# Block 0 of a recommendation tower: all eleven small tables picked by matmul, none gathered, tables laid over 128 partitions

## The chip, the cores and the metric
The kernel runs on one core of a Trainium2 chip. The metric is the device time of one execution in microseconds. Engines are TensorE (PE), VectorE (DVE), ScalarE (ACT), GpSimd (POOL) and SyncE (SP), which only issues transfers here.

## The reference
For each of 2048 samples 27 rows of 128 floats are looked up in 27 tables. All pairs of the 27 rows are multiplied (351 dot products), 16 dense features are appended, and three layers follow.

```python
e = jnp.stack([tbl_0[ids[:, 0]], tbl_1[ids[:, 1]], ..., tbl_26[ids[:, 26]]], axis=1)
xactions = jnp.einsum('bfd,bgd->bfg', e, e)
z = xactions[:, _TRIL_I, _TRIL_J]                 # strictly lower triangle
h = jnp.concatenate([z, dense_ctx], axis=1)
h = jnp.maximum(h @ W_top1 + b_top1, 0.0)         # 367 -> 512
h = jnp.maximum(h @ W_top2 + b_top2, 0.0)         # 512 -> 256
y = h @ W_top3                                    # 256 -> 1
```

Ten tables have 1000 rows, eight have 1250, eight 12500, one 125000.

## The kernel before
The samples are worked in 8 blocks of 256, each of two halves of 128. A row of a table comes into the tile `emb_t` (feature on the partition, one column for each sample and table) in one of two ways.

**Gathered.** Sixteen tables are read by an indirect transfer that GpSimd issues (`gather`, L401), one for a table and a half: 128 rows of 512 bytes into `emb`. Four gathers make a group. PE turns a group (`turn`, L444: four transposes into `p_turn`), and ScalarE copies it to `emb_t` (`copy_turned`, L681). `emb` holds one block, so a gather of block b+1 waits until PE has turned the same group of block b.

**Picked.** Eleven tables (the ten of 1000 rows and one of 1250) lie in SBUF from the start, split into a high and a low part in a reduced format (`parts`, `large_parts`): row p·c+k of a table lies in partition p, chunk k. DVE compares the ids of the samples, spread over all partitions, with the row number of a chunk (`make`, L857) and so makes a one-hot tile; PE multiplies table chunk and one-hot (`pick`, L468), four matmuls of 256 columns a chunk: two tables, two parts. A bank holds two tables (32 matmuls, eight chunks); the last, sixth bank has the one large table (20 matmuls, ten chunks, one-hots 256 wide). One-hots have five buffers: DVE waits for PE before it overwrites one. In blocks 0 and 1 a compare is one run of 512 ids (256 in the last bank), in later ones three runs of 171 (`ids_of`).

The tables come in twelve pieces through five slots (`load_piece`, three in `work`, two in half 1 of `emb`). ScalarE makes the high part (`high_of_piece`, L666), DVE subtracts it for the low part (`low_of_piece`, L863), and `piece_split` counts these. ROWS is 125, and a piece is two transfers, 120 and 5 partitions.

**Block 0** picks only the first eight tables (four banks, `PBANKS_0`). The other three, `EXTRA`, are gathered for both halves (`gather` behind the sixteen of each half, into `emb` slots that are already turned), turned by `turn_extra` and copied by `copy_turned_extra`. GpSimd so issues 19 gathers for each half of block 0 and 16 for each half of the other seven blocks: 262. Ahead of half 1 it waits for `piece_split` 5, since two slots lie there.

With all 27 columns in place PE makes the gram matrices (`grams`, L490: 64 products of 27 columns for a unit, four units a block), ScalarE copies them, SP stores them to memory and loads the pairs back as `z` (`load_z`), and PE runs the layers (L497, L519, L536), one block later and two for the second layer.

The order on every engine is written out by hand: `first_step` (block 0, and the picks of block 1), `step(b)` for b = 1 to 6 (turns and grams of block b, picks of b+1, layers of b-1 and b-2) and `last_step`, `last_layers`. `step(1)` begins with `turn(1, 0, 0)`, `last_step` with `turn(7, 0, 0)`. In `last_step` DVE copies every second group of turns (L886), ScalarE the others, and `grams(7, 2)` needs all four groups of half 1.

Of the kernel before, what the change touches and what calls it, by code (L numbers as in the profile page):

```python
# [7 lines left out]
F = len(VOCAB)  # L8
# [5 lines left out]
P = 128  # L14
# [6 lines left out]
ROWS = 125  # L21
WIDE = 120
SMALL, LARGE = 1000 // ROWS, 1250 // ROWS
# [23 lines left out]

PBANKS_0 = 4
STEPS_0 = SMALL * PBANKS_0
EXTRA = PLACES[NG + 2 * PBANKS_0:]  # L50
TURNS_0 = TURNS + HALVES

# [48 lines left out]
def dlrm_tower(nc, ids_g, ids_p, tables, dense_t, w1_pairs, w1_dense, b1, w2, b2, w3, out):  # L101
# [6 lines left out]
    with ctx:  # L108
# [9 lines left out]
        idx = sb("idx", [P, BLOCKS, HALVES, NG + len(EXTRA)], i32)  # L118
# [40 lines left out]
        gathered_extra = [sem(f"gathered_extra{h}") for h in range(HALVES)]  # L159
# [41 lines left out]
        def chunk_no(b, w, c):  # L201

            return (STEPS_0 + (b - 1) * STEPS if b else 0) + FIRST[w] + c + 1
# [4 lines left out]
        def banks_copied(b, w):  # L208
            return (PBANKS_0 + (b - 1) * PBANKS if b else 0) + w + 1

        def last_bank(b):
            return PBANKS - 1 if b else PBANKS_0 - 1

        def turns_done(b, h, g):

            return (TURNS_0 + (b - 1) * TURNS + h * GROUPS if b else h * (GROUPS + 1)) + g + 1

        def last_turn(b, h):
            return turns_done(b, h, GROUPS - 1 if b else GROUPS)
# [50 lines left out]
        def _(sp):  # L270
# [6 lines left out]
            def load_piece(i):  # L277
# [79 lines left out]
            load_piece(9)  # L357
            load_piece(10)
            for i in range(W_PIECES):
                load_weight(i)  # L360
# [27 lines left out]
        def _(pool):  # L388
# [9 lines left out]
            def gather(b, h, place, slot, landed):  # L398
                f = PLACES[place]
                at = place if place < NG else NG + EXTRA.index(f)  # L400
                pool.indirect_dma_start(  # L401
                    emb[:, h, slot], None, tables[f], bass.IndirectOffsetOnAxis(idx[:, b, h, at:at + 1], 0),
                ).then_inc(landed, 16)
# [11 lines left out]
            pool.wait_ge(idx_in[1], 16)  # L415
            for b in range(1, BLOCKS):
                for h in range(HALVES):
                    for g in range(GROUPS):

                        pool.wait_ge(turned, last_turn(0, h) if b == 1 else turns_done(b - 1, h, g))  # L420
                        for n in range(g * GROUP, (g + 1) * GROUP):
                            gather(b, h, n, n, gathered[h][g])
# [7 lines left out]
        def _(pe):  # L430
# [16 lines left out]
            def turn_extra(h):  # L447
                pe.wait_ge(gathered_extra[h], 16 * len(EXTRA))
                r = last_turn(0, h)
                pe.wait_ge(turned_copied, r - 2)  # L450
                for k in range(len(EXTRA)):
                    last = pe.transpose(p_turn[r % 2][:, k * P:(k + 1) * P], emb[:, h, k], ident[:])
# [555 lines left out]
```

## Time and profile before

| | us |
|---|---|
| median of three runs | 381.95 |
| lowest, highest | 381.75, 383.94 |
| time of the profiled execution | 384.59 |
| its span | 382.8 |

The mean granted clock of TensorE in it is 0.951. In the profile L12 is line 12 of the kernel; "PEld" is TensorE's load of weights. A gather shows as DMA_INDIRECT on POOL; its duration is that of GpSimd's part, and the data land later. An idle stretch before an instruction is named with what ended it; "issue" means that nothing the profile shows did.

### The profile page before, as it was taken

The page shows a single profiled execution, that of the slowest core. Times are in us where ns is not written, and L with a number is a line of the kernel's source. Part 1 is how long each engine was busy: PE and PEld are TensorE (multiplying, and loading weights), DVE is VectorE, ACT ScalarE, POOL GpSimd, SP SyncE. Part 2 cuts the span into 40 slices and gives each one's busy share as a digit, 9 for nine tenths or more (in the row PEclk, how much of TensorE's full clock was granted, in tenths as well). Part 3 has the DMA queues.
Part 4 walks back from the last instruction along what each step waited for, and adds up shares of the span by engine and source line. Part 5 has one row for each costly group of instructions (what it writes and reads, how often), then busy time and mean ns, then how long its engine had stood idle before and what let it go on. Part 6 is the DMA issues. An engine that isn't in the chain of part 4 may idle for free.

```text
span 382.8 us, 14063 instructions
## 1 busy us (share of the span) xinstructions
PE 336.6 (88%) x6290; PEld 318.9 (83%) x6290; DVE 262.5 (69%) x471; ACT 151.8 (40%) x262; POOL 268.4 (70%) x274
## 2 busy tenths in 40 slices
PE   0677988789999999999999999999999999773786
PEld 0667878779899989899999999899999998652786
DVE  3798569499789787868878787888787873101111
ACT  2372353413553435434452355334634345212414
POOL 6888777777777777777777777777777777772110
PEclk9999998889999999999999999999999999865789
DMA  7995344426433643253335342354226211620310
GB/s 168 251 247 117 104 104 148 132 91 198 115 86 76 197 114 84 64 199 87 105 72 191 92 114 70 110 161 123 73 61 210 78 51 54 215 72 25 149 32 1
DMA packets 33925, 44.40 MB, mean 116 GB/s; under 512 B 19051, under 2 KB 25832, under 8 KB 33866
## 3 DMA queue, kind: packets, MB, share of 16 engines
q1 hardware_dynamic: 24314, 25.96, 23.7%
q0 software_dynamic: 8512, 17.31, 16.6%
q8 instruction: 49, 0.80, 0.8%
q10 hardware_dynamic: 1040, 0.24, 0.3%
q14 instruction: 10, 0.08, 0.1%
HBM read 32.99 MB, written 10.49 MB: 114 GB/s over the span
## 4 chain that ended last, share of the span: by engine, by line
PE 59%; POOL 13%; DVE 8%; issue 7%; DMA 6%; SPq 3%; ACT 3%; ACTq 0%
PE p_pick L468 31%; POOL emb L401 13%; PE p_gram L490 9%; PE p_mlp L497 7%; PE p_turn L444 5%; DVE onehot L857 4%; DMA work<-in_tbl 4%; PE p_mlp L519 4%; SPq L265 3%; DVE parts L863 3%; PE p_mlp L536 1%; DMA gram_dram<-work 1%; PE p_turn L519 1%; PE p_pick L497 1%; DMA emb<-in_tbl,idx 1%
## 5 line engine op out<-in xcount | busy, mean ns | idle before, releaser
L401 POOL DMA_INDIRECT emb<-in_tbl,idx x262 | 265.1, 1012 | 80.7 <-issue 77.4
L857 DVE TENSOR_SCALAR onehot<-ids_wide,row_no 125x513 fp32r<-125x513 uint16 (+3 forms) x382 | 224.8, 644 | 52.3 <-PE p_pick L468 48.3
L468 PE MATMUL p_pick<-onehot,parts 125*128 125x256 f32 x1248 | 173.7, 292 | 21.7 <-DVE parts L863 17.2
L468 PEld LDWEIGHTS p_pick<-onehot,parts 125*128 125x128 f32 x1248 | 159.0, 195 | 24.2 <-issue 15.7
L675 ACT ACTIVATE emb_t<-p_pick 128x512 f32<-128x512 f32 (+1 forms) x46 | 39.7, 862 | 82.0 <-PE p_pick L468 81.7
L490 PE MATMUL p_gram<-emb_t 128*27 128x27 f32 x4096 | 56.9, 198 | 7.7 <-issue 5.5
L490 PEld LDWEIGHTS p_gram<-emb_t 128*27 128x27 f32 x4096 | 47.8, 110 | 18.9 <-issue 10.3
L681 ACT ACTIVATE emb_t<-p_turn 128x512 f32<-128x512 f32 x60 | 43.6, 728 | 21.4 <-PE p_turn L444 21.4
L444 PE MATMUL p_turn<-ident,emb 128*128 128x128 f32 x256 | 40.9, 284 | 8.6 <-DMA emb<-in_tbl,idx 8.5
L700 ACT ACTIVATE work<-p_gram 128x432 f32<-128x432 f32 x32 | 16.9, 528 | 60.0 <-PE p_gram L490 56.1
L444 PEld LDWEIGHTS p_turn<-ident,emb 128*128 128x128 f32 x256 | 29.8, 145 | 10.4 <-DMA emb<-in_tbl,idx 9.8
L497 PE MATMUL p_mlp<-z_parts,w_parts 117*128 117x256 f32 (+2 forms) x252 | 36.0, 290 | 0.8 <-DVE z_parts L874 0.6
L497 PEld LDWEIGHTS p_mlp<-z_parts,w_parts 117*128 117x128 f32 (+2 forms) x252 | 33.1, 196 | 1.4 <-DVE z_parts L874 0.9
L880 DVE TENSOR_TENSOR hid_parts<-work,hid_parts 128x256 fp32r<-128x256 f32 x32 | 13.7, 428 | 16.7 <-ACT hid_parts L724 16.7
L519 PE MATMUL p_mlp<-hid_parts,w_parts 128*128 128x256 f32 x168 | 23.1, 288 | 1.5 <-DVE hid_parts L880 1.5
L721 ACT ACTIVATE work<-p_mlp,b_sb 128x256 f32<-128x256 f32 x28 | 13.3, 474 | 26.9 <-PE p_mlp L497 26.7
L468 PE MATMUL p_pick<-onehot,large_parts 125*128 125x256 f32 x140 | 21.3, 300 | 1.5 <-DVE onehot L857 1.5
L519 PEld LDWEIGHTS p_mlp<-hid_parts,w_parts 128*128 128x128 f32 x168 | 20.8, 189 | 1.7 <-DVE hid_parts L880 1.7
L886 DVE COPY emb_t<-p_turn 128x512 f32<-128x512 f32 x4 | 2.8, 704 | 26.5 <-PE p_turn L444 26.5
L468 PEld LDWEIGHTS p_pick<-onehot,large_parts 125*128 125x128 f32 x140 | 18.3, 198 | 1.8 <-issue 1.6
L724 ACT ACTIVATE hid_parts<-work 128x256 fp32r<-128x256 f32 x32 | 13.4, 417 | 1.0
L265 POOL DMA_DIRECT2D work<-gram_dram x4 | 2.4, 622 | 15.2 <-DMA gram_dram<-work 15.2
(39 smaller groups left out, 101.1 us busy)
## 6 DMA issues: line engine op xcount, KB each, us to landing
gram_dram<-work SPq DMA_DIRECT2D x8, 864.0 KB, 3.9
work<-in_tbl SPq DMA_DIRECT2D x9, 480.0 KB
emb<-in_tbl,idx POOLq DMA_INDIRECT x262, 3.4
ids_wide<-in_ids_p SPq DMA_DIRECT2D x30, 129.0 KB
gram_dram<-work SPq DMA_DIRECT2D x8, 416.0 KB, 5.0
work<-gram_dram SPq DMA_DIRECT2D x84, 29.2 KB
ids_wide<-in_ids_p SPq DMA_DIRECT2D x9, 128.2 KB
emb<-in_tbl SPq DMA_DIRECT2D x2, 480.0 KB
```

The costliest lines, as they stand in the source:

```text
L265: eng.dma_start(z[0:ZROWS, c, q * SPAN:(q + 1) * SPAN], pairs).then_inc(loaded, 16)
L401: pool.indirect_dma_start(emb[:, h, slot], None, tables[f], bass.IndirectOffsetOnAxis(idx[:, b, h, at:at + 1], 0),).then_inc(landed, 16)
L444: last = pe.transpose(p_turn[r % 2][:, k * P:(k + 1) * P], emb[:, h, g * GROUP + k], ident[:])
L468: last = pe.matmul(p_pick[w % 2][:, cols], rows, onehot[:, hot, cols], start=c == 0 and part == 0 and n == tables_of(w)[0], stop=c == CHUN ...
L490: last = pe.matmul(p_gram[v % 2][32 * q:32 * q + F, k * F:(k + 1) * F], e, e, start=True, stop=True)
L497: last = pe.matmul(bank[:, 0:BLOCK], w1_parts[0:ZK[c], wp, c, n * P:(n + 1) * P], z_parts[0:ZK[c], zp, c], start=c == 0 and wp == zp == 0, ...
L519: last = pe.matmul(bank[:, 0:BLOCK], w2_parts[:, wp, n, m * P:(m + 1) * P], hid1_parts[:, hp, n], start=n == 0 and wp == hp == 0, stop=n = ...
L675: act.activation(embeddings(b % 2, NG + n[0], len(n), 0, BLOCK), p_pick[w % 2][:, 0:width(w)].rearrange("p (n s) -> p s n", s=BLOCK), ACT. ...
L681: act.activation(embeddings(b % 2, g * GROUP, GROUP, h * P, P), p_turn[turns_done(b, h, g) % 2][:].rearrange("p (k s) -> p s k", k=GROUP), ...
L700: act.activation(columns, p_gram[v % 2][:, 0:FILL * F].rearrange("p (k f) -> p f k", f=F), ACT.Copy).then_inc(gram_copied, 1)
L857: dve.tensor_scalar(onehot[:, made % ONEHOTS, 0:runs * run], ids, row_no[0:ROWS, number:number + 1], None, ALU.is_equal)\
L880: dve.tensor_tensor(hid1_parts[:, 1, n], hid[:, n % 2], hid1_parts[:, 0, n].bitcast(f32), ALU.subtract).then_inc(hid1_split, 1)
```

## The change
All eleven tables are picked in block 0 too. `PBANKS_0`, `EXTRA`, `turn_extra`, `copy_turned_extra` and the six extra gathers are gone; `first_step` of each engine is written anew: SP loads pieces 8 to 11 and the ids of banks 4 and 5 of block 0 earlier, DVE and ACT split these pieces before block 1's picks, and PE interleaves grams of block 0 with picks of block 1. Tables are padded to a multiple of 128 rows ahead of the launch, lie in 128 partitions, and a piece is one transfer.

```diff
-ROWS = 125
-WIDE = 120
-SMALL, LARGE = 1000 // ROWS, 1250 // ROWS
+ROWS = P
+SMALL, LARGE = -(-1000 // ROWS), -(-1250 // ROWS)
...
-SLOT = [0, 1, 2, 3, 4, 0, 1, 2, 0, 0, 0, 1]
+SLOT = [0, 1, 2, 3, 4, 0, 1, 2, 0, 1, 2, 1]
...
-                sp.dma_start(slot(i)[0:WIDE], rows[0:WIDE, cols]).then_inc(piece_in[SLOT[i]], 16)
-                sp.dma_start(slot(i)[WIDE:ROWS], rows[WIDE:ROWS, cols]).then_inc(piece_in[SLOT[i]], 16)
+                sp.dma_start(slot(i), rows[:, cols]).then_inc(piece_in[SLOT[i]], 16)
...
             load_piece(6)
+            load_wide(0, 4)
             load_piece(7)
-            load_wide(1, 4)
-            load_wide(1, 5)
+            load_wide(0, 5)
+            load_piece(8)
+            load_piece(9)
             wide_ahead(1, 0)
             wide_ahead(1, 1)
-            load_piece(8)
+            load_piece(10)
             load_piece(11)
...
-            for h in range(HALVES):
-                if h == 1:
-
-                    pool.wait_ge(piece_split, 5)
-                for n in range(NG):
-                    gather(0, h, n, n, gathered[h][n // GROUP])
-                pool.wait_ge(turned, turns_done(0, h, 0))
-                for k in range(len(EXTRA)):
-                    gather(0, h, F - len(EXTRA) + k, k, gathered_extra[h])
...
-                for w in range(1, PBANKS_0):
+                for w in range(1, PBANKS - 1):
                     low_of_piece(2 * w)
                     make(0, w, early)
                     low_of_piece(2 * w + 1)
                     make(0, w, late)
-                make(1, 0, all_of[0])
-                low_of_piece(8)
-                make(1, 1, all_of[1])
-                low_of_piece(9)
-                make(1, 2, all_of[2])
                 low_of_piece(10)
                 low_of_piece(11)
-                make(1, 3, all_of[3])
+                make(0, 5, all_of[5])
+                make(1, 0, all_of[0])
+                make(1, 1, all_of[1])
                 low_of_weight(0)
                 low_of_weight(1)
```

GpSimd's order, from its first gather to the first of block 1 (x is a count; the wait in brackets is ahead of that row). Before:

```order
L401 DMA emb<-in_tbl,idx 128x128 [waits idx_in0]
L401 DMA emb<-in_tbl,idx 128x128 x15
L401 DMA emb<-in_tbl,idx 128x128 [waits turned]
L401 DMA emb<-in_tbl,idx 128x128 x2
L401 DMA emb<-in_tbl,idx 128x128 [waits piece_split]
L401 DMA emb<-in_tbl,idx 128x128 x15
L401 DMA emb<-in_tbl,idx 128x128 [waits turned]
L401 DMA emb<-in_tbl,idx 128x128 x2
L401 DMA emb<-in_tbl,idx 128x128 [waits turned,idx_in1]
```

The same place in the changed kernel:

```order
L390 DMA emb<-in_tbl,idx 128x128 [waits idx_in0]
L390 DMA emb<-in_tbl,idx 128x128 x15
L390 DMA emb<-in_tbl,idx 128x128 [waits piece_split]
L390 DMA emb<-in_tbl,idx 128x128 x15
L390 DMA emb<-in_tbl,idx 128x128 [waits turned,idx_in1]
```

The two threes of extra gathers and their waits are gone. TensorE's order in the first step, from the fourth group of transposes on; before (L468 picks, L444 turns, L452 extra turns, L490 grams):

```order
L444 MATMUL p_turn<-ident,emb 128x128 x4
L452 MATMUL p_turn<-ident,emb 128x128 x3
L490 MATMUL p_gram<-emb_t 27x27 x64
L468 MATMUL p_pick<-onehot,parts 128x256 x32
L490 MATMUL p_gram<-emb_t 27x27 x64
L468 MATMUL p_pick<-onehot,parts 128x256 x32
L444 MATMUL p_turn<-ident,emb 128x128 x8
L468 MATMUL p_pick<-onehot,parts 128x256 x32
L444 MATMUL p_turn<-ident,emb 128x128 x4
```

The changed kernel from the same place (L445 picks, L429 turns, L467 grams):

```order
L429 MATMUL p_turn<-ident,emb 128x128 x4
L445 MATMUL p_pick<-onehot,parts 128x256 x32
L429 MATMUL p_turn<-ident,emb 128x128 x4
L445 MATMUL p_pick<-onehot,large_parts 128x256 x20
L429 MATMUL p_turn<-ident,emb 128x128 x4
L445 MATMUL p_pick<-onehot,parts 128x256 x8
L467 MATMUL p_gram<-emb_t 27x27 x32
L445 MATMUL p_pick<-onehot,parts 128x256 x12
L467 MATMUL p_gram<-emb_t 27x27 x32
L445 MATMUL p_pick<-onehot,parts 128x256 x12
L429 MATMUL p_turn<-ident,emb 128x128 x4
L467 MATMUL p_gram<-emb_t 27x27 x32
```

Two banks of block 0 (32 and 20 matmuls) stand ahead of the first gram, and the grams are cut into halves between picks of block 1.

## Rows read from the trace of the kernel before

**Rows 1.** The page: busy us, share of the span, instructions
```profile
PE 336.6 (88%) x6290; PEld 318.9 (83%) x6290; DVE 262.5 (69%) x471; ACT 151.8 (40%) x262; POOL 268.4 (70%) x274
```
**Rows 2.** List of waits: engine, line, releaser; us in total, times, longest
```profile
POOL emb L401 <- issue: 77.4, 254, 0.3
...
PE p_turn L444 <- DMA emb<-in_tbl,idx: 8.5, 4, 4.4
...
POOL emb L401 <- PE p_turn L444: 2.1, 7, 0.3
```
**Rows 3.** Gathers in stretches: start:end, length, busy (count), clock, DMA share, GB/s
```profile
2.78:104.10 101.32, 79.99 (x71) 0.95 0.58 154
104.10:346.48 242.38, 184.17 (x192) 0.98 0.39 111
```
**Rows 4.** Timeline of GpSimd: start, duration, instruction, idle before and its releaser
```profile
29.04 2.00 POOL L401 DMA_INDIRECT emb<-in_tbl,idx  x1 [0.30 <-issue]
31.34 2.32 POOL L401 DMA_INDIRECT emb<-in_tbl,idx  x1 [0.30 <-issue]
...
346.48 0.94 POOL L401 DMA_INDIRECT emb<-in_tbl,idx  x1 [0.30 <-issue]
```
**Rows 5.** Timeline of TensorE in the last step
```profile
324.30 0.66 PE L444 MATMUL p_turn<-ident,emb 128*128 128x128 f32 x4
...
331.16 0.66 PE L444 MATMUL p_turn<-ident,emb 128*128 128x128 f32 x4 [1.20 <-DMA emb<-in_tbl,idx]
332.65 1.47 PE L490 MATMUL p_gram<-emb_t 128*27 128x27 f32 x67 [0.84 <-issue]
...
337.83 2.38 PE L444 MATMUL p_turn<-ident,emb 128*128 128x128 f32 x8
...
343.95 0.66 PE L444 MATMUL p_turn<-ident,emb 128*128 128x128 f32 x4 [1.85 <-DMA emb<-in_tbl,idx]
348.99 1.12 PE L444 MATMUL p_turn<-ident,emb 128*128 128x128 f32 x4 [4.38 <-DMA emb<-in_tbl,idx]
```
**Rows 6.** Timeline of VectorE: low parts of pieces 4, 6 and 7
```profile
22.67 1.21 DVE L863 TENSOR_TENSOR parts<-emb,parts 125x1024 fp32r<-125x1024 f32 x1
...
28.91 1.21 DVE L863 TENSOR_TENSOR parts<-work,parts 125x1024 fp32r<-125x1024 f32 x1
...
31.63 1.21 DVE L863 TENSOR_TENSOR parts<-work,parts 125x1024 fp32r<-125x1024 f32 x1
```
**Rows 7.** Timeline of TensorE in the first step
```profile
26.65 4.04 PE L468 MATMUL p_pick<-onehot,parts 125*128 125x256 f32 x32 [1.70 <-DVE parts L863]
...
32.90 4.09 PE L468 MATMUL p_pick<-onehot,parts 125*128 125x256 f32 x32 [1.76 <-DVE parts L863]
...
38.91 1.80 PE L490 MATMUL p_gram<-emb_t 128*27 128x27 f32 x128 [1.15 <-ACT emb_t L688]
...
46.20 3.97 PE L468 MATMUL p_pick<-onehot,parts 125*128 125x256 f32 x32
...
75.45 0.81 PE L444 MATMUL p_turn<-ident,emb 128*128 128x128 f32 x4
78.13 3.30 PE L468 MATMUL p_pick<-onehot,parts 125*128 125x256 f32 x16 [1.86 <-DVE onehot L857]
```
**Rows 8.** One stretch, gathers (POOL) and one-hots (DVE), columns as in rows 3
```profile
57.60:73.25 15.65, 12.30 (x12) 0.86 0.44 132
...
57.60:73.25 15.65, 10.48 (x26) 0.86 0.44 132
```
**Rows 9.** Groups by form: one-hots 512 and 256 wide; busy, mean ns
```profile
L857 DVE TENSOR_SCALAR onehot<-ids_wide,row_no 125x512 fp32r<-125x512 uint16 x72 | 33.0, 501 | 11.8 <-PE p_pick L468 8.0 <-DMA ids_wide<-in_ids_p 3.8
...
L857 DVE TENSOR_SCALAR onehot<-ids_wide,row_no 125x256 fp32r<-125x256 uint16 x10 | 3.4, 383 | 0.1
```
**Rows 10.** Chain that ended last: start, us, what (a piece on its way)
```profile
51.15 4.15 DMA work<-in_tbl
```
**Rows 11.** A stretch: PE, PEld, DVE, ACT, POOL busy (counts), clock, DMA, GB/s
```profile
350.00:355.00 5.00, 2.52 (x171) 2.29 (x174) 1.70 (x4) 0.53 (x1) 0.00 (x0) 0.50 0.01 3
```

More of the change, by code:

```diff
@@ L46 @@
 IDS_ALL = (PBANKS - 1) * IDS_WIDE + IDS_LAST
[L48 to L51, printed above, removed]
 QUADS = 4
@@ L201, in chunk_no @@
         def chunk_no(b, w, c):
-            return (STEPS_0 + (b - 1) * STEPS if b else 0) + FIRST[w] + c + 1
+            return b * STEPS + FIRST[w] + c + 1
         def all_chunks(b, w):
@@ L356, in _ @@
             wide_ahead(1, 3)
-            load_piece(9)
-            load_piece(10)
-            for i in range(W_PIECES):
+            load_weight(0)
+            load_weight(1)
+            wide_ahead(1, 4)
+            wide_ahead(1, 5)
+            for i in range(2, W_PIECES):
                 load_weight(i)
@@ L396, in _, with gather @@
                                pattern=[[-1, P]], channel_multiplier=1).then_inc(ident_made, 1)
-            def gather(b, h, place, slot, landed):
-                f = PLACES[place]
-                at = place if place < NG else NG + EXTRA.index(f)
+            def gather(b, h, n):
                 pool.indirect_dma_start(
-                    emb[:, h, slot], None, tables[f], bass.IndirectOffsetOnAxis(idx[:, b, h, at:at + 1], 0),
-                ).then_inc(landed, 16)
+                    emb[:, h, n], None, tables[PLACES[n]], bass.IndirectOffsetOnAxis(idx[:, b, h, n:n + 1], 0),
+                ).then_inc(gathered[h][n // GROUP], 16)
             pool.wait_ge(idx_in[0], 16)
-            for h in range(HALVES):
-                if h == 1:
-                    pool.wait_ge(piece_split, 5)
-                for n in range(NG):
-                    gather(0, h, n, n, gathered[h][n // GROUP])
-                pool.wait_ge(turned, turns_done(0, h, 0))
-                for k in range(len(EXTRA)):
-                    gather(0, h, F - len(EXTRA) + k, k, gathered_extra[h])
-            pool.wait_ge(idx_in[1], 16)
-            for b in range(1, BLOCKS):
+            for b in range(BLOCKS):
+                if b == 1:
+                    pool.wait_ge(idx_in[1], 16)
                 for h in range(HALVES):
+                    if b == 0 and h == 1:
+                        pool.wait_ge(piece_split, 5)
                     for g in range(GROUPS):
-                        pool.wait_ge(turned, last_turn(0, h) if b == 1 else turns_done(b - 1, h, g))
+                        if b > 0:
+                            pool.wait_ge(turned, turns_done(b - 1, h, g))
                         for n in range(g * GROUP, (g + 1) * GROUP):
-                            gather(b, h, n, n, gathered[h][g])
+                            gather(b, h, n)
             pool.wait_ge(z_split, LAST * ZCHUNKS)
@@ L445, in turn @@
                 last.then_inc(turned, 1)
[L447 to L452, printed above, removed]
-                last.then_inc(turned, 1)
             def pick(b, w, chunks=None):
                 chunks = range(CHUNKS[w]) if chunks is None else chunks
-                if b == (0 if w < PBANKS_0 else 1):
+                if b == 0:
                     pe.wait_ge(piece_split, 2 * w + 2)
@@ L543, in first_step @@
             def first_step():
-                for w in range(PBANKS_0):
+                for w in range(GROUPS):
                     pick(0, w)
                     turn(0, 0, w)
-                turn_extra(0)
-                grams(0, 0, all_of)
-                pick(1, 0)
-                grams(0, 1, all_of)
-                pick(1, 1)
+                pick(0, 4)
                 turn(0, 1, 0)
+                pick(0, 5)
                 turn(0, 1, 1)
+                pick(1, 0, range(0, 2))
+                grams(0, 0, fore)
+                pick(1, 0, range(2, 5))
+                grams(0, 0, hind)
+                pick(1, 0, range(5, SMALL))
+                turn(0, 1, 2)
+                grams(0, 1, fore)
+                pick(1, 1, early)
+                grams(0, 1, hind)
+                pick(1, 1, late)
+                turn(0, 1, 3)
                 pick(1, 2)
-                turn(0, 1, 2)
-                pick(1, 3)
-                turn(0, 1, 3)
+                pick(1, 3, early)
+                grams(0, 2, fore)
+                pick(1, 3, late)
                 pick(1, 4)
-                turn_extra(1)
-                pick(1, 5, range(0, 4))
-                grams(0, 2, fore)
-                pick(1, 5, range(4, LARGE))
                 grams(0, 2, hind)
+                pick(1, 5)
             def step(b):
@@ L994 @@
     }
-    laid |= {f"tbl_{f}": given[f"tbl_{f}"] for f in range(F)}
+    laid |= {f"tbl_{f}": given[f"tbl_{f}"] for f in GATHERED}
+    for f in PICKED:
+        laid[f"tbl_{f}"] = _np.pad(given[f"tbl_{f}"], ((0, -VOCAB[f] % ROWS), (0, 0)))
     arrays, ap = {}, {}
```

60 lines of the change are left out of this document (26 added, 34 removed).

## The prediction

> **What bounds the kernel now.** I began with the busy shares [rows 1]: TensorE (PE) 88%, VectorE (DVE) 69%, GpSimd (POOL) 70%. That would point to PE. The list of waits says otherwise [rows 2]. GpSimd has 254 gaps of 0.3 us that end in "issue", nothing released it, and its seven gaps put down to a PE transpose are 0.3 us each as well. So it never waits from its first gather on: it issues the next gather as soon as it can. PE does wait for it, 8.5 us in four places. The gathers' own rows [rows 3] give the pace. From the first at 2.78 us to the 71st at 104.10 us 70 steps take 101.32 us, 1.45 us each. From there to the last at 346.48 us 191 steps take 242.38 us, 1.27 us each, and an undisturbed one is 0.94 us behind a gap of 0.30, 1.25 us from start to start [rows 4]. PE's end of the program [rows 5] shows where the chain leaves GpSimd: PE idles 1.85 us before the transposes at 343.95 and 4.38 us before those at 348.99, both until a gather lands, and everything behind (two grams, three layers twice, the store) hangs on those. From the last gather's issue to the end of the 382.8 us span are 36.3 us. **The time is the number of gathers times their pace, plus what stretches them early on, plus this tail.** In steady state PE is nearly as full, so I have to ask whether it can follow a faster GpSimd.
>
> **Gathers removed.** The changed kernel has 256 instead of 262: 32 in block 0, not 38. None of its waits bites: the wait on the pieces ahead of half 1 asks for the fifth low part, which is split at 23.9 us [rows 6], and the 17th gather comes later than that (29.04 us before, [rows 4]). The waits on transposes have large room: gather 71, which overwrites what PE transposes at 75.45 us [rows 7], starts at 104.10 us, 28 us later. Six steps at 1.25 us: **-7.5 us**. Lower bound of the gain from this term: none of it can get lost on GpSimd's own queue, as nothing else is on it.
>
> **What stretches a gather.** The undisturbed gather is 0.94 us. At 29.04 us one takes 2.00 and at 31.34 us one takes 2.32 [rows 4], and beside them DVE runs the subtraction of a piece's low part, 28.91 to 30.12 and 31.63 to 32.84 us [rows 6]. Each gather ends 0.8 to 0.9 us after the subtraction does (31.04 and 33.66 us): it is held until DVE is through. All twelve subtractions remain, with 128 partitions for 125, same length. Four of them (pieces 8 to 11) move from 43 to 57 us forward to about 35 to 42 us, so their phase against the gathers changes. Bounds per subtraction are 0 and 1.38 us (2.32 less 0.94). The excess of the first 71 gathers is 101.32 - 70 x 1.25 = 13.8 us, mostly these twelve. I take no change, with +-1.5 us for new phases.
>
> The other user is the one-hot compare in block 0 and 1 (512 wide). In 57.60 to 73.25 us DVE does 26 of them and four weight subtractions, while 12 gather starts, 11 steps, take 15.65 us [rows 8]: 15.65 - 11 x 1.25 = 1.9 us of excess, at most 0.073 us a compare. The compares of later blocks (513 wide) leave gathers at 1.25 us. The change adds eight compares 512 wide and ten 256 wide to block 0, so 18 x 0.073 = 1.3 us at most, less for the narrow ones: **+0.9 us**. Upper bound: each added compare holds a gather for its whole length, 8 x 0.46 (33.0 us over 72) + 10 x 0.34 (3.4 over 10) = 7.1 us [rows 9].
>
> The Trainium skill, page "SBUF — State Buffer", section "Who interferes with whom", speaks against this change: a tensor_scalar in a 2-port mode and a GpSimd instruction exclude each other for a whole instruction, so the added compares could stop the gathers for all of their time; by that the gain would be 0.4 us instead of 6.6. The same section infers that a tensor_tensor does not stall descriptor generation, and the trace disagrees (2.00 and 2.32 us beside the subtractions). That GpSimd stands blocked until VectorE is done, it agrees with.
>
> **PE's first step.** Added are 32 matmuls (fifth bank) and 20 (sixth) for block 0; gone are six transposes. 32 matmuls take 4.09 us [rows 7], 20 then 2.6 us. Is PE later at its next step? Its banks start at 26.65 and 32.90 us: 6.25 us apart, because DVE must make two low parts and eight one-hots for each. So the fifth bank starts at about 39.1 us, if pieces 8 and 9 are there. Their slots are freed by the splits of pieces 5 and 6 (the later at 30.1 us, [rows 6]), a piece took up to 4.15 us to come [rows 10], so they are there by 35 us. Fifth bank to 43.2; then two low parts (1.2 + 0.3 us) and ten narrow compares (3.4 us) on DVE to about 46.3 us, sixth bank and transposes to 46.8 us. What is left of the step is PE's own: five banks of block 1 (5 x 3.97 = 19.9), the last one (2.5), three grams at 1.8 (5.4) and two groups of transposes (0.8): 28.6 us, so **75.4 us against 75.45 before**. The added 6.7 us of matmuls go into time in which PE now stands: before 38.91 us for copies, and from there to 75 us for one-hots that were held up by late pieces. A block's weights reach DVE behind the second bank and may hold it: I allow 0 to +3 us. The picks' DVE time (7.1 us more) lies beside PE's work in the same way.
>
> **Can PE follow at the end?** PE enters the last step at 324.30 us in both. Before, its first gram there starts at 332.65 us and the transposes behind it at 337.83, although a gram takes 1.8 us in [rows 7]; it has issue gaps, of which I know no cause. This I keep. With gathers there already, the 1.20 us before 331.16 goes, so the gram ends at 336.6; then eight transposes (1.0), a gram (1.8), eight more transposes and a copy: the last transposes could start at about 340.3 us. The gathers allow them at 348.99 - 6.6 = 342.4 us. **So GpSimd still sets the end, by 2 us**, and PE may be 2 us late without cost; beyond that each us costs one.
>
> The tail after that is the same work. PE's granted clock is 0.50 in 350 to 355 us [rows 11], the lower of its two levels (1.2 of 2.4 GHz), after the idle stretch of 4.38 us. With the last idle stretch some 2 us for 4.4, the clock may stay up: grams and the next products between 349 and 358 us would gain 0 to 2.4 us (estimated as half of the 5 us in which PE works on them). I take 0, as the waits don't vanish.
>
> **One transfer a piece** and 128 partitions: SP issues twelve DMAs less, and a piece moves 512 KB for 500. That helps PE's first bank only, which is hidden by the gathers: 0. Without that cover it would be worth what a piece lands earlier: between -0.1 us (2.4% of 4.15) and, if the 120-row and the 5-row transfer had shared engines badly, one part in nine of it, 0.5 us.
>
> **Sum:** -7.5 + 0.9 + 0 + 0 = -6.6 us. The profiled execution (span 382.8, time 384.59 us) would be 378.0; the median of 381.95 lies 2.6 us below that execution, so the median becomes **375.3 us**.
>
> **Rivals.**
> 1. *The lock eats the gain.* The added compares hold gathers in full and the moved subtractions meet gathers worse. For it: gathers held to the subtraction's end [rows 4, 6]. Against: 0.073 us a compare in [rows 8]. Gain 7.5 - 7.1 = 0.4 us: 381.5 us. Chance 7%.
> 2. *PE becomes the bound.* It is 3 to 7 us late out of the first step (weights late on DVE, one-hots behind PE's need), less the 2 us of room: 376 to 380, say 378.5 us. For it: 28.6 us of PE work without a gap is more than it manages now, the stretch from 46.20 to 75.45 having several gaps. Against: those gaps come from pieces that are loaded earlier now. Chance 14%.
> 3. *Slower.* PE's clock falls to its lower level during the packed part of the first step. One row shows it: 16 matmuls in 3.30 us at 78.13 us, where half of 4.09 is usual [rows 7]. That is 1.6 times as long; over all of 28.6 us +17 us, less 2 of room, less the 6.6 gained: +8, so 390 us. It decides from 8.6 us of lateness, that is 14 us of such work. Against: the banks at 26.65, 32.90 and 46.20 us, each behind waits, kept to 4.1 us or less. Chance 3%.
> 4. *The change brings nothing*, since PE's own steps set the end: excluded unless 340.3 is 8 us too early; counted in 2 and 3.
>
> My forecast has 76%. Its own range is 372.8 to 376.8 (the tail's 2.4 us down, new phases 1.5 us up). To hold 8 in 10 and take in half of rival 2: **372.6 to 378.6**. One per cent is 3.8 us, about what a measurement tells from no change: faster below 378.1 us, 0.83 (forecast, part of rival 2); within 1%, 0.13; slower 0.04.
>
> **What would show it.** 256 gathers, still with gaps of 0.3 us only, the last at about 339.9 us; excess in the first 65 near 14.7 us. PE's first transposes of step 1 at 75 to 78 us, of the last step at 324 to 327. An idle wait of PE for a gather ahead of the very last transposes (about 2 us): if it is missing, PE is the bound and rival 2 holds. If gathers beside 512-wide compares of block 0 take 1.3 us and more each, rival 1 does. A tail longer or shorter than 36.3 us is the clock's doing.

## The result, and the profile after

The changed kernel takes 379.69 us (median of 17 runs, 376.73 to 382.91) beside 382.55 us before (17 runs, 380.43 to 385.84). The medians differ by 2.9 us. The ratio, from executions in the faster of two states that both kernels show, is 0.9913, 95% interval 0.9889 to 0.9937: 0.9% or 3.3 us faster, where 6.6 us were forecast. 379.69 us lies above the range of 372.6 to 378.6. Two later measurements gave 0.9937 and 0.9919.

The profiled execution spans 378.4 us. From its page, the busy shares, and the chain that ended last by engine:

```profile
PE 341.0 (90%) x6336; PEld 321.9 (85%) x6336; DVE 269.1 (71%) x489; ACT 152.9 (40%) x262; POOL 265.2 (70%) x268
...
PE 81%; POOL 9%; issue 4%; ACT 2%; DMA 1%; DVE 1%; ACTq 0%; POOLq 0%
```

GpSimd was 13% of that chain and PE 59% of it before. Its waits, and PE's for it, in the list of waits (columns as in [rows 2]):

```profile
POOL emb L390 <- issue: 76.8, 252, 0.3
...
PE p_turn L429 <- DMA emb<-in_tbl,idx: 4.5, 2, 3.1
...
POOL emb L390 <- PE p_turn L429: 0.9, 3, 0.3
```

GpSimd still never waits, as foretold. PE's two waits for gathers have another place: both are in the first step. The gathers in stretches, to be held against [rows 3]:

```profile
99.24:341.50 242.26, 184.05 (x191) 0.99 0.39 112
2.79:99.24 96.45, 76.96 (x64) 0.96 0.50 158
```

The late stretch has the old pace (242.26 us for 191 steps). The early one has 64 steps in 96.45 us, 16.45 us more than at 1.25 us a step; before it was 13.8. So the last gather is issued at 341.50 us, 5.0 us earlier, not 6.6. This is one execution: in two further profiles of the same kernel the excess is 15.55 and 13.82 us and the last gather is issued at 340.02 and 337.30 us. What stretches gathers, the timelines of GpSimd and VectorE show; here are GpSimd's gathers around 30 us:

```profile
26.70 1.99 POOL L390 DMA_INDIRECT emb<-in_tbl,idx  x1 [0.30 <-issue]
29.00 2.31 POOL L390 DMA_INDIRECT emb<-in_tbl,idx  x1 [0.31 <-issue]
31.62 1.02 POOL L390 DMA_INDIRECT emb<-in_tbl,idx  x1 [0.30 <-issue]
32.94 1.98 POOL L390 DMA_INDIRECT emb<-in_tbl,idx  x1 [0.30 <-issue]
35.23 2.31 POOL L390 DMA_INDIRECT emb<-in_tbl,idx  x1 [0.30 <-issue]
...
63.84 2.87 POOL L390 DMA_INDIRECT emb<-in_tbl,idx  x1 [0.30 <-issue]
```

and VectorE's work beside them:

```profile
26.57 1.21 DVE L838 TENSOR_TENSOR parts<-work,parts 128x1024 fp32r<-128x1024 f32 x1
...
29.29 1.21 DVE L838 TENSOR_TENSOR parts<-work,parts 128x1024 fp32r<-128x1024 f32 x1
...
32.80 1.20 DVE L838 TENSOR_TENSOR parts<-work,parts 128x1024 fp32r<-128x1024 f32 x1
...
35.52 1.21 DVE L838 TENSOR_TENSOR parts<-work,parts 128x1024 fp32r<-128x1024 f32 x1
...
61.69 6.77 DVE L832 TENSOR_SCALAR onehot<-ids_wide,row_no 128x512 fp32r<-128x512 uint16 x16
```

Held gathers end 0.8 to 0.9 us behind the subtraction (one subtraction ends at 27.78 us, the gather beside it at 28.69). The two engines have fallen into step: two subtractions and three gathers both take 6.2 us (26.57 to 32.80, 26.70 to 32.94), and the pattern 1.99, 2.31, 1.02 repeats. Held gathers of these two lengths stand in [rows 4] too. And at 63.84 us, inside a run of sixteen compares without a gap, one gather is held for 2.87 us.

PE's timeline of the first step, for [rows 7]:

```profile
41.03 3.21 PE L445 MATMUL p_pick<-onehot,large_parts 128*128 128x256 f32 x20
47.36 0.66 PE L429 MATMUL p_turn<-ident,emb 128*128 128x128 f32 x4 [3.12 <-DMA emb<-in_tbl,idx]
47.77 1.96 PE L445 MATMUL p_pick<-onehot,parts 128*128 128x256 f32 x8
...
78.21 0.60 PE L429 MATMUL p_turn<-ident,emb 128*128 128x128 f32 x4
80.98 3.29 PE L445 MATMUL p_pick<-onehot,parts 128*128 128x256 f32 x16 [2.17 <-DVE onehot L832]
```

PE stands 3.12 us for the eighth group of gathers and reaches step 1 at 78.21 us, not 75.4. And its last step, for [rows 5]:

```profile
327.54 0.66 PE L429 MATMUL p_turn<-ident,emb 128*128 128x128 f32 x4
...
334.46 1.00 PE L467 MATMUL p_gram<-emb_t 128*27 128x27 f32 x70 [0.84 <-ACT emb_t L663]
...
341.01 1.97 PE L429 MATMUL p_turn<-ident,emb 128*128 128x128 f32 x8
...
344.55 1.21 PE L429 MATMUL p_turn<-ident,emb 128*128 128x128 f32 x8
346.61 2.26 PE L467 MATMUL p_gram<-emb_t 128*27 128x27 f32 x218 [0.85 <-ACT emb_t L663]
351.46 0.58 PE L467 MATMUL p_gram<-emb_t 128*27 128x27 f32 x38 [2.60 <-issue]
351.97 5.93 PE L474 MATMUL p_mlp<-z_parts,w_parts 117*128 117x256 f32 x36
```

No wait for a gather is left. PE comes 3.2 us later into this step, its first gram takes 6.55 us (334.46 to 341.01) beside 5.18 before, the eight transposes behind it take 1.90 us at a granted clock of 0.50, and between the last two grams it stands 2.60 us in "issue", with nothing that released it. From the first record of these two grams to the end of the span are 31.8 us, 31.9 before.

### The profile page after: what moved, and what is told of

It is laid out like the page before. It is cut to its first block, busy times and chain, and to the rows that moved or that the text cites. A ratio compares the mean times of both kernels' runs of the same rounds, so it can differ in the third digit from the quotient of the medians.

```text
span 378.4 us, 14158 instructions
## 1 busy us (share of the span) xinstructions
PE 341.0 (90%) x6336; PEld 321.9 (85%) x6336; DVE 269.1 (71%) x489; ACT 152.9 (40%) x262; POOL 265.2 (70%) x268
## 4 chain that ended last, share of the span: by engine, by line
PE 81%; POOL 9%; issue 4%; ACT 2%; DMA 1%; DVE 1%; ACTq 0%; POOLq 0%
PE p_pick L445 42%; PE p_gram L467 15%; POOL emb L390 9%; PE p_mlp L474 8%; PE p_turn L429 7%; PE p_mlp L496 5%; PE p_mlp L513 2%; DMA emb<-in_tbl,idx 1%; PE p_turn L496 1%; PE p_pick L474 1%; ACT work L704 1%; PE p_gram L474 1%; DMA idx<-in_ids_g 0%; ACT emb_t L663 0%; DVE w_parts L843 0%
## 5 line engine op out<-in xcount | busy, mean ns | idle before, releaser
L390 POOL DMA_INDIRECT emb<-in_tbl,idx x256 | 262.0, 1023 | 78.8 <-issue 76.8
L832 DVE TENSOR_SCALAR onehot<-ids_wide,row_no 128x513 fp32r<-128x513 uint16 (+3 forms) x400 | 231.8, 635 | 57.5 <-PE p_pick L445 53.6
L445 PE MATMUL p_pick<-onehot,parts 128*128 128x256 f32 x1280 | 176.7, 290 | 18.8 <-DVE parts L838 15.7
L445 PEld LDWEIGHTS p_pick<-onehot,parts 128*128 128x128 f32 x1280 | 161.1, 193 | 21.8 <-issue 13.3
L657 ACT ACTIVATE emb_t<-p_pick 128x512 f32<-128x512 f32 (+1 forms) x48 | 41.2, 859 | 83.4 <-PE p_pick L445 83.3
L467 PE MATMUL p_gram<-emb_t 128*27 128x27 f32 x4096 | 58.5, 196 | 8.1 <-issue 4.9
L467 PEld LDWEIGHTS p_gram<-emb_t 128*27 128x27 f32 x4096 | 47.5, 107 | 20.4 <-issue 10.5
L429 PE MATMUL p_turn<-ident,emb 128*128 128x128 f32 x256 | 40.2, 281 | 4.5 <-DMA emb<-in_tbl,idx 4.5
L429 PEld LDWEIGHTS p_turn<-ident,emb 128*128 128x128 f32 x256 | 29.7, 144 | 6.1 <-DMA emb<-in_tbl,idx 4.9
L445 PE MATMUL p_pick<-onehot,large_parts 128*128 128x256 f32 x160 | 23.7, 293 | 0.0
L445 PEld LDWEIGHTS p_pick<-onehot,large_parts 128*128 128x128 f32 x160 | 20.3, 189 | 0.8 <-DVE onehot L832 0.5
```

The costliest lines, as they stand in the source:

```text
L390: pool.indirect_dma_start(emb[:, h, n], None, tables[PLACES[n]], bass.IndirectOffsetOnAxis(idx[:, b, h, n:n + 1], 0),).then_inc(gathered[h ...
L445: last = pe.matmul(p_pick[w % 2][:, cols], rows, onehot[:, hot, cols], start=c == 0 and part == 0 and n == tables_of(w)[0], stop=c == CHUN ...
L467: last = pe.matmul(p_gram[v % 2][32 * q:32 * q + F, k * F:(k + 1) * F], e, e, start=True, stop=True)
L657: act.activation(embeddings(b % 2, NG + n[0], len(n), 0, BLOCK), p_pick[w % 2][:, 0:width(w)].rearrange("p (n s) -> p s n", s=BLOCK), ACT. ...
L832: dve.tensor_scalar(onehot[:, made % ONEHOTS, 0:runs * run], ids, row_no[0:ROWS, number:number + 1], None, ALU.is_equal)\
```

## The experiments

Theory P: PE sets the end of the changed kernel. Theory G: GpSimd still does, and only its gathers' stretching ate the gain. For each run "last gather" is the time of its issue. Runs measured together share their chip and the runs of before. Medians of one kernel move by about 1 us between such series (before from 382.15 to 383.21), so ratios are compared. Cuts within an edit are marked by dots.

**One part alone: 128 partitions and one transfer a piece, on the kernel before.**

```diff
-ROWS = 125
+ROWS = P
...
-                sp.dma_start(slot(i)[0:WIDE], rows[0:WIDE, cols]).then_inc(piece_in[SLOT[i]], 16)
-                sp.dma_start(slot(i)[WIDE:ROWS], rows[WIDE:ROWS, cols]).then_inc(piece_in[SLOT[i]], 16)
+                sp.dma_start(slot(i), rows[:, cols]).then_inc(piece_in[SLOT[i]], 16)
```

> The kernel before with one part of the change alone: tables over 128 partitions, one transfer a piece; the six extra gathers stay. Theory P (TensorE sets the end of the changed kernel) and theory G (GpSimd still does) both say this part is worth nothing by itself while GpSimd sets the end: TensorE's first bank about 2 us earlier (10.7 for 12.98 us), the last gather's issue at 346.5 us +-1.5, time within 1.5 us of before. A rival, that this part is harmful because earlier subtractions meet more gathers, says the last gather 2 to 3 us later and the time +2 to +3 us.

Ratio 0.9999 (0.9955 to 1.0043), last gather 343.92 us. PE's first bank came at 10.56 us, 2.4 us earlier than before, and it was worth nothing in the time, although the last gather came 2.6 us earlier than in the profile of before. So this part alone gives no gain; what gain there is comes from the rest of the change.

**Does GpSimd set the end? The last four gathers left out, of either kernel.**

```diff
+                        if (b, h, g) == (LAST, 1, GROUPS - 1):
+                            continue
                         for n in range(g * GROUP, (g + 1) * GROUP):
...
```

PE no longer waits for this group and turns stale rows.

> The changed kernel without the last four gathers (block 7, half 1, last group): that group is turned from stale rows, so its columns are left out of the lookup. GpSimd's chain ends 5 us earlier. Theory P: 0 to 1 us faster than the changed kernel. Theory G: 3 to 5 us faster.

> The kernel before without its last four gathers (block 7, half 1, last group; that group is turned from stale rows, so its columns are left out of the lookup). GpSimd's chain ends 5 us earlier. Theory P (before was bound by GpSimd, the changed kernel by TensorE a few us below): the 4.38 us wait goes, but the issue gaps behind the last transposes grow by 2 to 3 us, so 1.5 to 3 us faster than before. Theory G (GpSimd's chain carries over in full): 5 us faster.

Before: ratio 0.9896 (0.9855 to 0.9936), 4.0 us faster, between the 1.5 to 3 us of theory P and the 5 of theory G; GpSimd did set its end. Changed kernel: 0.9985 (0.9943 to 1.0027), last gather at 335.12 us and no faster at all than the changed kernel's own 0.9913 to 0.9937. Theory G falls. That it came out slower than these is not explained; the changed kernel itself was not in that series, and the edit of the transposes below, which was, gave 0.9929. Five microseconds of gathers are worth 4 us in the one kernel and nothing in the other.

**What holds a gather?** The low parts made from one SBUF input.

```diff
...
-                dve.tensor_tensor(piece_parts(i, 1), slot(i), piece_parts(i, 0).bitcast(f32), ALU.subtract)\
-                    .then_inc(piece_split, 1)
+                dve.tensor_scalar(piece_parts(i, 1)[:, 0:n - 1], bass.AP(src, at, [[row, P], [r - 1, 3], [1, r]]),
+                                  row_no[:, 0:1], None, ALU.is_equal)
+                dve.tensor_scalar(piece_parts(i, 1)[:, n - 1:n], bass.AP(src, at + n - 1, [[row, P], [1, 1]]),
+                                  row_no[:, 0:1], None, ALU.is_equal).then_inc(piece_split, 1)
```

> The changed kernel, with the low part of each piece made by a compare of one SBUF input in three runs of 341 columns and one of a single column, for the subtraction of two inputs (so the low parts of the tables are left out and replaced by zeros and ones). VectorE's time is nearly the same. Theory L (a subtraction with two SBUF inputs holds a gather until it ends): the gathers of 2.0 to 2.3 us in the first 40 us are gone, the last gather is issued 8 to 10 us earlier (332 for 341.5 us), TensorE's wait of 3.12 us in the first step is gone; the end moves by 0 to 3 us, since TensorE then sets it alone. Rival (gathers are held by the full DMA queues at the start): they stay at 2.0 to 2.3 us.

Of nine gathers of 1.88 us or more in a second profile of the changed kernel (up to 65 us) one is left, that beside the run of compares; the last is issued at 330.35 us. GpSimd's timeline up to 65 us, all rows above 1.5 us:

```profile
62.35 2.87 POOL L390 DMA_INDIRECT emb<-in_tbl,idx  x1 [0.30 <-issue]
```

So the two-input subtractions cost the gathers about 8 us (the early excess is 7.46 us, beside 15.55 in that second profile), and full DMA queues did not hold them. The ratio is 0.9904 (0.9871 to 0.9937), beside 0.9937 (0.9909 to 0.9965) of the changed kernel in the same series: 7 to 11 us of gathers, again for nearly nothing. PE did its last transposes from 340.46 us, although the gathers would have allowed them near 333.

**PE late out of the first step.** The transposes moved behind work that needs no gather (ScalarE's copies follow them):

```diff
                 pick(0, 5)
-                turn(0, 1, 1)
                 pick(1, 0, range(0, 2))
                 grams(0, 0, fore)
                 pick(1, 0, range(2, 5))
                 grams(0, 0, hind)
+                turn(0, 1, 1)
                 pick(1, 0, range(5, SMALL))
-                turn(0, 1, 2)
                 grams(0, 1, fore)
                 pick(1, 1, early)
+                turn(0, 1, 2)
```

> The changed kernel, with the second and third group of transposes of half 1 moved behind work that needs no gather. Theory P: the waits of 3.12 and 1.34 us for gathers in the first step shrink to 1.34, TensorE enters step 1 some 3 us earlier (75 for 78.2 us), and the end follows until the last gather's landing (about 344 us) binds: 1 to 2 us faster than the changed kernel. Theory G: step 1 starts earlier but the end doesn't move, 0 us.

The 3.12 us wait went and step 1 began at 76.39 us, not 3 us earlier: the three profiles of the unedited changed kernel have 78.21, 79.69 and 76.83. The last step began at 324.12 us, 2.3 to 3.4 us earlier than in these. Ratio 0.9929 (0.9883 to 0.9976): no difference from the changed kernel can be told. Two more edits, then, first alone and then with it: the last weight piece's subtraction behind the first five one-hots of step 1 (for the wait of 2.17 us at 80.98),

```diff
-                low_of_weight(4)
...
-                make(b + 1, 0, range(2))
+                make(b + 1, 0, range(ONEHOTS if b == 1 else 2))
+                if b == 1:
+                    low_of_weight(4)
```

> The changed kernel; the subtraction of the last weight piece moved on VectorE behind the first five one-hots of step 1. TensorE's wait of 2.17 us for a one-hot in step 1 goes, its last step starts 2 us earlier. Theory S (TensorE's instruction supply and the last gather set the end between them): 0 to 1.5 us faster than the changed kernel, the gaps behind the last transposes still 4 to 5 us in sum or, where TensorE waits for a gather, less. Theory G: 0.

> The same plus the transposes of half 1 moved as in e_turns_later. TensorE enters step 1 some 2 to 3 us and the last step some 4 to 5 us earlier than in the changed kernel (322.5 to 323.5 for 327.5 us). Theory S: TensorE waits for the last gathers again; 1 to 3 us faster than the changed kernel.

and ScalarE's z loads behind two of its copies:

```diff
                 copy_turned(LAST, 0, 2)
+                copy_gram(LAST, 0)
+                copy_turned(LAST, 1, 0)
                 act.wait_ge(z_split, (LAST - 1) * ZCHUNKS)
...
                 load_pairs(act, (LAST - 1) % 2, 2, z_in[2])
-                copy_gram(LAST, 0)
-                copy_turned(LAST, 1, 0)
```

> The same, plus ScalarE's issue of its z loads of block 6 moved behind its copies of the first gram and of the first group of half 1 in the last step. Where these copies held TensorE (4.12 us in e_few_grams), it starts the last groups earlier. Against e_both_later: 0 to 1 us faster.

> The same, plus the low parts made from one SBUF input as in e_one_input (the low parts of the tables are left out). No gather is held, the last is issued 8 to 10 us earlier than in e_three_later. Theory S: TensorE's supply alone sets the end; 1 to 3 us faster than e_three_later, with 4 to 5 us of gaps behind the last transposes. Theory G would say 8 us.

| kernel | ratio (95%) | last step at | last gather | PE's wait before the last transposes |
|---|---|---|---|---|
| weight later | 0.992 (0.9884 to 0.9956) | 322.97 | 340.15 | 2.68 |
| both later | 0.9894 (0.9855 to 0.9933) | 318.19 | 339.65 | 2.83 |
| three later | 0.9939 (0.9905 to 0.9974) | 321.48 | 339.17 | 3.78 |
| three, one input | 0.9849 (0.9796 to 0.9902) | 322.81 | 330.14 | 0 |

A PE that enters the last step 3 to 9 us earlier than in those three profiles (326.39 to 327.54 us) waits for the last gathers again. Its best ratio is 0.9894, against 0.9913, 0.9937 and 0.9919 of the changed kernel: within the error. With both limits moved (the last row, which leaves out the low parts) 0.9849: clear of the row above it, but its interval touches those of the changed kernel. Three later is no better than both later, so no gain from ScalarE's new order can be told.

**The slow first gram and the gaps.** Are the z loads the cause?

```diff
+                if b == LAST - 1:
+                    sp.wait_ge(turned, turns_done(LAST, 1, 0))
                 sp.wait_ge(gram_stored, (b + 1) * 16)
```

with ScalarE's loads and copies moved alike.

> The changed kernel, with the z loads of block 6 (SP's eight and ScalarE's four) held until TensorE has done the first transposes of half 1 of block 7. Theory P with cause A (the first gram of the last step is starved because the z loads occupy the DMA engines): that gram takes about 2 us instead of 6.5, TensorE reaches the last transposes 4 us earlier, the end follows by 1 to 2 us until the last gather binds, unless the later z loads themselves bind. With cause B (the gaps have nothing to do with these loads): the gram still takes 5 to 6.5 us, time 0 to +3 us.

Not shown. The dribble of short runs (x70, x29, x4, x7, x18) went, but the gram still took 4.55 us (332.42 to 336.97), of which 2.45 us one clean gap after record 111. In the one-input run, whose z loads were not moved, the gram looks the same: 111 records, a gap of 2.49 us, 4.18 us in all. The z loads then came late (a wait of 1.50 us at layer 1), ratio 0.9998 (0.9954 to 1.0043), worse than the changed kernel.

Most of the first two grams left out (4 of 64 products):

```diff
-                for k in samples:
+                for k in (samples[-1:] if b == LAST and v < 2 else samples):
```

> The changed kernel, with 4 of 64 gram products for the first two units of block 7 (the others left out). Theory S (in the last step TensorE runs out of instructions after every 128 gram records and waits for more): TensorE waits for gathers instead, the last units find their instructions there, and the gaps of 2.3 to 2.6 us between the last two units shrink below 1.7 us in sum; layer 1 of block 6 starts 2 to 4 us earlier (348 to 350 for 352 us). Theory W (these gaps belong to the last units' own work and its waits): the gaps stay as they are, and layer 1 starts only when the last gather's landing allows, 351 us or later.

PE's timeline in it:

```profile
341.34 1.94 PE L429 MATMUL p_turn<-ident,emb 128*128 128x128 f32 x8 [4.12 <-ACT emb_t L663]
344.12 2.69 PE L467 MATMUL p_gram<-emb_t 128*27 128x27 f32 x202 [0.84 <-issue]
348.09 0.66 PE L467 MATMUL p_gram<-emb_t 128*27 128x27 f32 x54 [1.28 <-issue]
```

Ratio 0.9858 (0.9821 to 0.9896), one gap of 1.28 us, beside 0.9937 (0.9909 to 0.9965) of the changed kernel in the same series. Less work for PE near the end pays 3 us where 7 to 11 us of gathers paid nearly nothing. It agrees with a supply of instructions that runs out where grams stand densely. The same timeline in the changed kernel's second profile has two gaps, 128 records apart and a whole gram's time each:

```profile
346.51 1.16 PE L467 MATMUL p_gram<-emb_t 128*27 128x27 f32 x91 [0.84 <-issue]
350.05 1.64 PE L467 MATMUL p_gram<-emb_t 128*27 128x27 f32 x127 [2.38 <-issue]
354.10 0.68 PE L467 MATMUL p_gram<-emb_t 128*27 128x27 f32 x38 [2.41 <-issue]
```

The span of that execution is 381.0 us.

The traces show what ends these gaps. From 348 to 351 us of the first profile, where the gap from 348.87 to 351.46 us lies, the core's only DMA traffic is one packet of the queue that carries instructions:

```profile
DMA packets 1, 0.02 MB, mean 5 GB/s; under 512 B 0, under 2 KB 0, under 8 KB 0
...
q8 instruction: 1, 0.02, 2.5%
```

It starts at 348.84 us and takes 1.18 us. In the second profile such packets start at 347.63 and 351.48 us, and PE goes on at 350.05 and 354.10. In the kernel before one starts at 352.28 and PE goes on at 354.59. In the twenty profiles of this document lie 29 such gaps among the last 256 gram records, and each ends 2.2 to 2.9 us behind the start of such a packet. The one of record 91 in the first profile started at 344.99 us, when PE still had transposes to do, and cost no gap. A packet has 16384 bytes and there are about 50 in an execution, about one for every 256 of TensorE's 6336 matmuls and 6336 weight loads (12672 / 256 = 49.5); few grams, with 480 fewer, has 48 packets. The queue's rows do not name the engine, but times and count leave little else: PE runs out of instructions and stands until the next packet is in.

> The changed kernel once more, beside the runs of this call. Ratio to before 0.991 +-0.003 as first measured; 128 TensorE gram records between two issue gaps of 2 us and more at the end, whatever theory.

Over all traces: in three of the old instruction order, without added products, one gap lies among the last 256 gram records, after record 135, of 1.64 to 1.92 us. In twelve of the new one the gaps come after 91 and 218 (with few grams, 240 records fewer, after 202); eight have both (4.0 to 5.0 us in sum), four only one (1.3 to 2.6). From the first record of these grams to the end of the span are 31.9 to 32.9 us in the three, 33.9 to 36.1 in the eight and 30.4 to 32.2 in the four: a second gap costs over 2 us. If the place follows from the count of PE's instructions, it can be shifted:

```diff
             pe.wait_ge(gram_zeroed, 1)
+            for _ in range(42):
+                pe.matmul(p_turn[0][0:F, 0:F], ident[:, 0:F], ident[:, 0:F], start=True, stop=True)
             first_step()
```

> The changed kernel with 42 products of 27 columns (84 records) ahead of the first step, where TensorE waits 10 us for the tables. Theory B (TensorE stands in issue every 128 gram records, at points fixed by the count of its instructions): the points move from record 91 and 219 of the last 256 to about record 7 and 135, one gap of some 2 us instead of two, the stretch from the last transposes to layer 1 of block 6 falls by 2 to 2.6 us, time 1 to 2.5 us below the changed kernel. Theory C (the gaps follow how long TensorE waited before, not the count): the gaps stay at 91 and 219.

> Control: 10 products (20 records). Theory B: gaps at about record 71 and 199, two of them, time as the changed kernel +-1 us. Theory C: at 91 and 219.

> The kernel before with 22 products (44 records) ahead. Theory B: the gap at record 135 of the last 256 moves to about 91 and a second comes at 219; the stretch behind the last transposes grows from 7 to 9 us or more, time 1 to 2.5 us above before. Theory C: nothing changes.

> The changed kernel with transposes and weight piece moved (as e_both_later) and the 42 products ahead. Theory B: one gap, and TensorE waits for the last gather: the best of all, ratio to before 0.985 +-0.004. Theory C: as e_both_later, 0.989.

Every gap that came lies where theory B puts it, and none at 91 and 218 is left in the changed kernel, as theory C would have had it. Of the places named for them, record 7 (84 ahead) and record 71 (20 ahead) had no gap. With 84 records ahead:

```profile
345.65 1.72 PE L467 MATMUL p_gram<-emb_t 128*27 128x27 f32 x134 [0.84 <-ACT emb_t L665]
349.61 1.42 PE L467 MATMUL p_gram<-emb_t 128*27 128x27 f32 x122 [2.25 <-issue]
```

With 20 ahead, a gap after 198:

```profile
344.32 2.01 PE L467 MATMUL p_gram<-emb_t 128*27 128x27 f32 x198 [0.84 <-ACT emb_t L665]
348.52 0.69 PE L467 MATMUL p_gram<-emb_t 128*27 128x27 f32 x58 [2.19 <-issue]
```

And the old order with 44 records ahead, now with the new order's two gaps (this execution took 387.46 us, among the longest of its kernel):

```profile
351.35 1.33 PE L490 MATMUL p_gram<-emb_t 128*27 128x27 f32 x92 [0.84 <-issue]
355.17 1.79 PE L490 MATMUL p_gram<-emb_t 128*27 128x27 f32 x127 [2.50 <-issue]
359.24 0.68 PE L490 MATMUL p_gram<-emb_t 128*27 128x27 f32 x37 [2.27 <-issue]
```

What it does to the time is less clear: 0.9841 (0.9792 to 0.989) with 42 products, 0.9859 (0.9817 to 0.9902) with 10, where theory B said no gain, and 1.0018 (0.9979 to 1.0058) for the old order, where it said slower. So 42 products and none were measured once more, side by side.

> The changed kernel once more, beside e_shift42_again. Ratio to before 0.992 +-0.003 by every theory.

> The changed kernel with the 42 small products ahead of the first step, as e_shift42. Theory B (issue points fixed by the count of TensorE's instructions cost 2 us where two of them lie in the last two gram units): 0.984 to 0.988, 1.5 to 3 us below the changed kernel of the same call. Rival (the first ratio was the chip's): the same as the changed kernel.

0.9919 (0.9883 to 0.9955) and 0.9922 (0.9888 to 0.9955): no difference. That the shift saves time by itself is not shown; its first ratio was not met again. What remains is the place of the gaps, the instruction packets at them, and that a gap costs about 2 us in the execution that has it.

The version with moved transposes, moved weight piece and 42 products took 376.47 us beside 383.21 us, ratio 0.9813 (0.9766 to 0.9861). It is the fastest measured that computes everything, but timed in one series only, in which the 42 products alone had 0.9841, not met again. PE waited 4.25 us for the last gathers in it.

## Why the prediction was wrong

Right: that GpSimd set the end before (-4.0 us when its last four gathers went), that it never waits, that the transfer's form is worth nothing by itself, and the direction. Rival 1 did not come: it needed an early excess of 13.8 + 7.1 = 20.9 us, and three profiles have 16.45, 15.55 and 13.82.

The step that failed is **"So GpSimd still sets the end, by 2 us"**. It put PE's last transposes at 340.3 us and what the gathers allow at 342.4. What came, in us, with 2.5 us from the last gather's issue to the transposes as before (346.48 to 348.99):

| changed kernel | last gather | gathers allow | PE's last transposes | span |
|---|---|---|---|---|
| first profile | 341.50 | 344.0 | 344.55 | 378.4 |
| second (`e_after_again`) | 340.02 | 342.5 | 343.70 | 381.0 |
| third (`e_after_third`) | 337.30 | 339.8 | 342.44 | 376.4 |

PE is the later one each time and waits for no gather there. The forecast's 2 us of room were not there, so the gain ended where PE's own path begins. The runs without gathers, with unheld gathers and with few grams show it, each in its way. Rival 2 had this mechanism, 378.5 us; I gave it 14%. In the first profile the span is 2.2 us longer than the forecast has it, and all of that lies ahead of the last transposes (344.55 for 342.4); in the second 1.3 us lie ahead of them and 3.5 behind, where two instruction gaps are. The third span nearly equals the 376.2 us that the forecast has for it (382.8 - 6.6), and that is luck: it has no wait for a gather ahead of the last transposes, and the prediction itself named a missing wait as the sign of rival 2.

The terms that put PE too early:

- **"75.4 us against 75.45 before".** Step 1 began at 78.21 us (79.69 and 76.83 in the others). I gave the second group of half 1 to PE without asking when its gathers land. PE stood 3.12 us for them, in place of the wait for one-hots that the sum had there: the sixth bank and these transposes were done at 47.8 us, for 46.8 in the sum. The other 1.8 us lie behind: 30.4 us to step 1, for 28.6, the first eight matmuls in 1.96 us at a granted clock of 0.53. The +2.8 us were inside my 0 to +3, but I had kept 0.
- **"PE enters the last step at 324.30 us in both".** It entered at 327.54, 326.45 and 326.39 us, where four profiles of the old order have 320.51 to 324.81.
- **"It has issue gaps, of which I know no cause. This I keep".** The first gram took 6.55, 5.55 and 5.59 us, not 5.18.
- **"Then eight transposes (1.0)".** They took 1.90 us in all three. In the first profile the granted clock was 0.50 there, the lower level, as it was in the same place before.

Two terms of the sum:

- **Gathers.** The count and the pace held, -7.5 us. "I take no change, with +-1.5 us for new phases", and +0.9 us for the compares, make 14.7 us of early excess. The first profile has 1.7 us more, the second 0.9 more, the third 0.9 less. So this term was about right, and it isn't why the forecast failed. How the excess divides between subtractions' phases and the compares was not separated.
- **"The tail after that is the same work".** In the first profile its time is the same too, 31.8 us behind the first record of the last two grams, for 31.9, but out of other parts. These grams ran at a granted clock of 0.97 instead of 0.50 (before, PE had idled 4.38 us for a gather ahead of them) and took 0.8 us less of PE's time (2.76 for 3.56); the instruction gap between them grew by 1.0. In eight of the twelve profiles of the new order a second gap comes, worth over 2 us, and the sum had none.

Nor is the profiled execution the median. I took the median 2.6 us below it, as in the three runs of before. In the changed kernel it lies 0.7 us below (380.36, 379.69), and before's own median moved by 0.6 us, to 382.55, when more runs were there.

## What to carry to other kernels

When two engines run nearly level, the room of the second is the bound of every gain on the first: put both ends beside each other to the microsecond, and count the second one's late arrival and its own idle "issue" rows against that room before you give the first one's saving to the sum. Where an engine stands in "issue", look whether an instruction transfer is under way. Moving work earlier calls for the landing time of all it needs, in the new timeline and not in the old. And two measurements of one edit can differ by as much as a cause of 2 us (0.9841 and 0.9922 here): compare what was measured side by side, and repeat what surprises.

## What the runs showed of the hardware

- A gather issued on GpSimd while VectorE runs a tensor_tensor on two SBUF operands takes until about 0.9 us behind its end: 2.0 to 2.3 us for 0.94. A compare of one operand in three uneven runs does not hold it (last gather 330.35 for 337.3 to 341.5 us). The Trainium skill, "SBUF — State Buffer", section "Who interferes with whom", has the contention of two-input instructions with GpSimd's reads, and this agrees. The section also infers that a tensor_tensor does not stall descriptor generation; the gathers here, which GpSimd issues, were held. Inside a run of compares single gathers took 2.87 and 3.66 us.
- TensorE stands in "issue" for 1.3 to 2.7 us at places 128 recorded gram matmuls apart (each with its weight load), where these stand densely at the end. All 29 of these gaps in the twenty profiles end 2.2 to 2.9 us behind the start of a transfer of 16384 bytes on the instruction queue; there are about 50 such transfers for 12672 matmuls and weight loads. The places follow from how many instructions come before them: 84 records ahead moved them 84 records forward, modulo 128.
- Whether a given place costs a gap varies between executions: the transfer at 344.99 us, which started while TensorE had transposes to do, cost none. Having waited 3.78 us just before did not spare one.
